# Taking the skip term of a graph layer from the split normalised rows in SBUF

**Trace summary.** One profiled execution on the slowest core, in us unless ns is written; L12 is line 12 of the kernel. 1 busy time (PEld: TensorE's weight loads), 2 busy tenths in 40 slices (PEclk: granted clock), 3 DMA queues, 4 the chain that ended last, 5 costly groups with the idle time before them and its releaser, 6 DMA issues.

```text
span 971.3 us, 14361 instructions
## 1 busy us (share of the span) xinstructions
PE 955.4 (98%) x4548; PEld 745.8 (77%) x4548; DVE 760.8 (78%) x1332; ACT 675.7 (70%) x847; POOL 376.5 (39%) x301
## 2 busy tenths in 40 slices
PE   8999999999999999999999999999999999999996
PEld 3458787878787877878787877787878878787995
DVE  5678788888888888979797979799988888565443
ACT  1267868787877787877778787878787777553442
POOL 7953032334343323323232323232333331556555
PEclk9999999999999999999999999999999999999998
DMA  9999999999999999999999999999999999345520
GB/s 350 402 364 369 347 327 363 325 372 333 388 343 391 352 363 335 360 339 350 342 346 344 354 352 336 359 335 347 335 372 342 310 324 331 124 127 158 153 59 25
DMA packets 96153, 304.69 MB, mean 314 GB/s; under 512 B 12368, under 2 KB 22480, under 8 KB 96080
## 3 DMA queue, kind: packets, MB, share of 16 engines
q1 hardware_dynamic: 89712, 287.54, 82.1%
q0 software_dynamic: 6224, 15.94, 4.4%
q10 hardware_dynamic: 144, 0.30, 0.1%
HBM read 289.67 MB, written 14.52 MB: 313 GB/s over the span
## 4 chain that ended last, share of the span: by engine, by line
PE 89%; POOL 5%; DVE 2%; issue 1%; DMA 1%; ACT 0%; DVEq 0%; POOLq 0%; SPq 0%; ACTq 0%
PE agg L849 47%; PE agg L854 23%; PE hb L889 9%; PE yb L972 3%; PE agg L972 2%; PE hb L925 2%; POOL rs L449 2%; POOL tmp L458 2%; PE tb L902 1%; PE tb L879 1%; POOL h_f L458 1%; PE lb L934 1%; DMA xb<-in_x 1%; POOL out_x L509 1%; POOL rs L446 0%
## 5 line engine op out<-in xcount | busy, mean ns | idle before, releaser
L619 DVE TENSOR_TENSOR a_lo<-raw,a_hi 128x1024 fp32r<-128x1024 f32 x480 | 571.8, 1222 | 93.6 <-ACT a_hi L522 92.2
L522 ACT ACTIVATE a_hi<-raw 128x1024 fp32r<-128x1024 f32 x480 | 506.6, 1060 | 143.9 <-PE agg L854 87.9
L849 PE MATMUL agg<-a_hi,xw_hi 128*128 128x512 f32 x960 | 386.5, 403 | 0.2 <-ACT a_hi L522 0.2
L849 PE MATMUL agg<-a_hi,xw_lo 128*128 128x512 f32 x960 | 380.7, 397 | 0.0
L854 PE MATMUL agg<-a_lo,xw_hi 128*128 128x512 f32 x960 | 302.6, 397 | 0.0
L849 PEld LDWEIGHTS agg<-a_hi,xw_hi 128*128 128x128 f32 x960 | 181.2, 189 | 53.5 <-issue 10.2
L854 PEld LDWEIGHTS agg<-a_lo,xw_hi 128*128 128x128 f32 x960 | 180.9, 189 | 44.3 <-DVE a_lo L619 0.4
L849 PEld LDWEIGHTS agg<-a_hi,xw_lo 128*128 128x128 f32 x960 | 181.0, 189 | 40.4
L502 POOL DMA_INDIRECT records<-rec,pos_b x64 | 102.3, 1598 | 256.8 <-DVE pos_b L808 242.2
L484 POOL TENSOR_TENSOR veps<-mv,eps 128x4 f32<-128x4 f32 x16 | 16.4, 1025 | 278.0 <-DVE mv L764 278.0
L489 POOL TENSOR_SCALAR rec<-rec,mv,rstd 128x128 f32<-128x128 f32 x32 | 86.1, 2692 | 1.7
(11 more groups left out here) (146 smaller groups left out, 770.8 us busy)
## 6 DMA issues: line engine op xcount, KB each, us to landing
raw<-in_adj SPq DMA_DIRECT2D x512, 512.0 KB, 5.6
raw<-records SPq DMA_DIRECT2D x43, 132.0 KB, 2.1
xb<-in_x SPq DMA_DIRECT2D x22, 256.0 KB, 6.6
recs<-records SPq DMA_DIRECT2D x28, 132.0 KB, 3.6
recs<-in_x SPq DMA_DIRECT2D x10, 256.0 KB, 7.4
wd<-in_Wd POOLq DMA_DIRECT2D x4, 512.0 KB, 7.6
records<-zrec SPq DMA_DIRECT2D x8, 132.0 KB
records<-rec,pos_b POOLq DMA_INDIRECT x64
```

The source lines that it names most:

```text
L522: nc.scalar.activation(a_hi[:, t % RING], raw[:, t % RAW], ACT.Copy).then_inc(adj_hi, 1)
L619: nc.vector.tensor_tensor(a_lo[:, t % RING], raw[:, t % RAW], a_hi[:, t % RING].bitcast(F32), ALU.subtract).then_inc(adj_lo, 1)
L849: nc.tensor.matmul(agg[B % 2][:], wt[:, j, :], a_hi[:, t % RING, q, :], start=(j == 0 and wt is xw_hi), stop=False)
```

**Starting point.**

- time, median of 3: 973.31 us (973.21 to 973.47)
- profiled execution: 973.15 us, span 971.3 us
- granted TensorE clock: 0.997 of full speed
- TensorE (PE) busy: 955.4 us, 98% of the span
- VectorE (DVE) busy: 760.8 us, 78%
- ScalarE (ACT) busy: 675.7 us, 70%
- GpSimd (POOL) busy: 376.5 us, 39%
- PE busy in 300 to 400 us: 100.00 us, DVE 85.60, ACT 79.24, DMA share 0.96 at 355 GB/s
- chain that ended last: PE 89%, POOL 5%, DVE 2%, issue 1%, DMA 1%
- waits of PE's weight loads for a_lo (L854): 0.4 us, once
- waits of ACT's rounding (L522) for loads of adj: 55.4 us, 117 times; for PE 87.9 us, 216 times
- loads of x for the skip term: 16 of 256 KB

**Task.**

```python
def _L0_gnn_ref(X, A_hat, w, W_agg):
    agg = jnp.matmul(jnp.matmul(A_hat, X), W_agg)
    agg = jax.nn.relu(agg)
    s = jax.nn.sigmoid(w)[:, None]
    return s * agg + (1.0 - s) * X

def _L0_ffn_ref(x, W1, b1, Wg, bg, Wd, bd):
    H = gelu(x @ W1 + b1)
    probs = softmax(H @ Wg + bg)
    e = argmax(probs)
    return probs[e] * (H @ Wd[e] + bd[e])      # the expert chosen for each row

x = x + _L0_gnn_ref(_layernorm(x), adj, w, W_agg)   # x1
x = x + _L0_ffn_ref(_layernorm(x), ...)
```

**Modification.** The second load of x and its waits are gone. As the normalised row times the deviation plus the mean is x, the skip term becomes (deviation + 1 - s) times the normalised row, plus the mean. ScalarE does it for the high half with the mean as bias (as many operations as before); the low half comes in through four multiply-adds on VectorE into `rec`, for tiles 0 and 1 in tick 5, for tiles 2 and 3 in tick 6, ahead of the addition that makes x1. The coefficients take three small operations, one a reciprocal, in place of four.

```diff
--- before.py
+++ after.py
@@ -80,7 +80,6 @@
 POOL_IDX = 12
 POOL_WD = 4 * CHUNKS
 POOL_PUT = 42
-SP_X = -12
 SP_ZERO = 45
 LATE = 16
 
@@ -304,7 +303,7 @@
         adj_lo = sem("adj_lo")
         adj_mm = sem("adj_mm")
 
-        xs_in = sem("xs_in")
+        x_lo_done = sem("x_lo_done")
         agg_out = sem("agg_out")
         relu_done = sem("relu_done")
         skip_done = sem("skip_done")
@@ -382,18 +381,9 @@
                     ahead += 1
                 for t in range(n * CPU, (n + 1) * CPU):
                     load(t)
-            last = max(n for n in range(UNITS) if n % XB == 0)
-            sp.wait_ge(su_xn, (last + 1) * 2)
-            sp.wait_ge(su_xn_pool, (last + 1) * 2)
-            nc.sync.dma_start(xb[:, 0], x[:, 0]).then_inc(xs_in, 16)
-
             for t in range(CHUNKS, END):
                 if t < TICKS:
                     load(t)
-                b = block_at(t, SP_X)
-                if b is not None and b >= 1:
-                    sp.wait_ge(x1_done, b)
-                    nc.sync.dma_start(xb[:, 0], x[:, b]).then_inc(xs_in, 16)
                 e = t - closed(PARTS - 1, SP_ZERO)
                 if 0 <= e < E:
                     if e == 0:
@@ -535,13 +525,14 @@
                     nc.scalar.activation(s, s, ACT.Sigmoid).then_inc(s_done, 1)
 
             def skip(b, k):
-                if k == 0:
-                    act.wait_ge(xs_in, 16 * (b + 1))
+
+                if k == 0 and b >= 1:
+                    act.wait_ge(x1_done, b)
                 i = b * TPB + k
-                nc.scalar.activation(xb[:, 0, k, :], xb[:, 0, k, :], ACT.Identity, bias=skip_b[:, i:i + 1],
+                nc.scalar.activation(xb[:, 0, k, :], xw_hi[:, i, :].bitcast(F32), ACT.Identity, bias=mv1[:, i, 0:1],
                                      scale=skip_a[:, i:i + 1]).then_inc(skip_done, 1)
 
-            act.wait_ge(su_skip, 4)
+            act.wait_ge(su_skip, 3)
             for k in range(TPB):
                 skip(0, k)
 
@@ -654,13 +645,9 @@
                 if n == UNITS:
                     dve.wait_ge(s_done, 1)
                     nc.vector.tensor_scalar(skip_a[:], s[:], -1.0, 1.0, ALU.mult, ALU.add).then_inc(su_skip, 1)
-                    dve.wait_ge(su_skip, 1)
-                    nc.vector.tensor_tensor(skip_a[:], skip_a[:], rs1[:], ALU.mult).then_inc(su_skip, 1)
+                    nc.vector.reciprocal(skip_b[:], rs1[:]).then_inc(su_skip, 1)
                     dve.wait_ge(su_skip, 2)
-                    nc.vector.scalar_tensor_tensor(skip_b[:], mv1[:, :, 0], -1.0, skip_a[:], ALU.mult, ALU.mult
-                                                   ).then_inc(su_skip, 1)
-                    dve.wait_ge(su_skip, 3)
-                    nc.vector.tensor_scalar(skip_a[:], skip_a[:], 1.0, None, ALU.add).then_inc(su_skip, 1)
+                    nc.vector.tensor_tensor(skip_a[:], skip_a[:], skip_b[:], ALU.add).then_inc(su_skip, 1)
 
             def bc(v):
                 return v[:].unsqueeze(2).to_broadcast([P, TPB, E])
@@ -745,10 +732,21 @@
             for t in range(CHUNKS, END):
                 if t < TICKS:
                     split(t)
+                for k in range(TPB):
+                    b = block_at(t, DVE_X1 - 1 + k // 2)
+                    if b is not None:
+
+                        if k == 0:
+                            dve.wait_ge(relu_done, b * (TPB - 1) + 2)
+                        if k == 2:
+                            dve.wait_ge(relu_done, (b + 1) * (TPB - 1))
+                            dve.wait_ge(tb_free, TB_N[(0, b)] + 1)
+                        i = b * TPB + k
+                        nc.vector.scalar_tensor_tensor(rec[:, b % 2, k, 0:C], xw_lo[:, i, :].bitcast(F32), skip_a[:, i:i + 1],
+                                                       rec[:, b % 2, k, 0:C], ALU.mult, ALU.add).then_inc(x_lo_done, 1)
                 b = block_at(t, DVE_X1)
                 if b is not None:
-                    dve.wait_ge(relu_done, (b + 1) * (TPB - 1))
-                    dve.wait_ge(tb_free, TB_N[(0, b)] + 1)
+                    dve.wait_ge(x_lo_done, (b + 1) * TPB)
                     dve.wait_ge(skip_done, (b + 1) * TPB)
                     nc.vector.tensor_tensor(rec[:, b % 2, :, 0:C], rec[:, b % 2, :, 0:C], xb[:, 0], ALU.add
                                             ).then_inc(x1_done, 1)
```

**Effect.** New time over old: 1.0044, so close to no change.

The changed kernel took 977.17 us (median of 6, 977.0 to 980.04), the kernel before 973.26 us beside it (median of 6, 973.0 to 973.57). The ratio is 1.0044, with a 95% interval of 1.0034 to 1.0054: 3.9 us slower. The profiled execution has a span of 975.2 us, against 971.3 us.

The account below looks back on a forecast made before the run. The prediction took TensorE to bound the kernel where the change acts. It added 6.7 us of stalls in fourteen blocks and 0.7 us in the tail to 973.3 us, giving 980.7 us, range 974.2 to 985.0.

Parts of the forecast that it names:

- TensorE bounds, and the loads of x are not on its path: Where the change acts TensorE is busy 100.00 of 100.00 us; not reading 4 MB of x does not shorten the path.
- The delay of x1: VectorE's four multiply-adds a block, 1.3 us less about 0.2 us of idle gap, end x1 about 1.15 us later.
- The slack from the split of adj behind the normalisation to its product: Split ends at 386.14, product starts at 386.92: 0.78 us, or about 0.55 us if the weight load must wait too.
- The stall: Delay of 1.15 us less the slack stalls TensorE 0.37 to 0.6 us a block, say 0.48; fourteen blocks: 6.7 us.
- All blocks taken as equal: Fourteen blocks were taken to have the same schedule and the same stall, 6.7 us together.
- the one behind it: Block 14, inside the expert work, was said to have more slack and lose nothing.
- The tail: Two tiles' multiply-adds fit VectorE's 7.05 us idle time; the other two tiles' follow the last relu, 0.7 us on the path.
- The start: The preparation at the start, one small operation fewer with a reciprocal among them, was said to be even.
- The rival of the forecast: Adjacency loads land earlier, slack exceeds 1.15 us in every block: 973 or 972.5 us; chances: within 0.2% 0.14, faster 0.07.

**Why the prediction was right in direction and range, and too high in its sum.**

The forecast was 980.7 us in a range of 974.2 to 985.0, and the time was 977.17 us, against 973.26 us before. The main cause of the 3.9 us is the one that it named: VectorE's four multiply-adds a block, placed ahead of x1, make the statistics, GpSimd's power and the normalisation later, and the split of adj queued behind the normalisation then comes too late for TensorE. Without the multiply-adds the kernel took 972.51 us, and the kernel before 972.86 us beside it. A stretch below is the 32 ticks in which one block of 512 rows is multiplied and the block in front of it is finished; a tick is one 512 KB load of adj and its six products.

1. **TensorE bounds, and the loads of x are not on its path.** This held in the ordinary blocks: with the loads gone and the multiply-adds left out, the ratio to before was 0.9995 (0.9986 to 1.0005). With 14 of the loads put back into the changed kernel it took 979.36 us where the changed kernel took 977.83 us beside it, but ordinary blocks showed no difference in the traces but for two single steps of +0.4 and -0.25 us; whether the loads cost tenths in the tightest places is open.

2. **The delay of x1 (the addition that ends a block's skip term), forecast as 1.15 us: four multiply-adds of 0.33 us, less 0.2 us of idle time that they fill.** It was 0.84 us. The multiply-adds start 0.26 us apart and not 0.33 us, which was an estimate from a row of single operations of 0.353 us; a duration is not a distance. The same holds for the gap: the splits around it start 0.33 us further apart than back to back (1.14 us), though the row shows 0.24 us idle. The first two multiply-adds cost 0.19 us net, the other two 0.65 us.

3. **The slack from the split of adj behind the normalisation to its product, forecast as 0.78 us, or 0.55 us if the weight load counts.** The first product had 0.73 us, near the higher one. Against the trace before, with TensorE's lag so far taken off, the weight load came 0.34 us late and this product only 0.11 us, so 0.23 us of a weight load's lateness cost it nothing; a late weight load started 0.05 us after the split's end, which is the rest of the 0.78 us. The Trainium skill, TensorE: Matmul & The Clock Gate, section Step-by-step: what each phase is for, says that the next tile's weights load while this tile's matmul runs; the trace agrees: before the change that weight load, 0.19 us long, started 0.23 us ahead of its product, together with the product in front of it.

4. **The stall, forecast as 0.48 us in each of 14 blocks, 6.7 us.** This is the step that failed, in its size. With 0.84 us of delay and 0.73 us of slack it was 0.11 us for the first product. The second product of the same tick, whose weights load behind the first ones, came 0.10 us later still, which the forecast had left out: together 0.21 us in each of 11 blocks, 2.3 us. (In a second execution nine of the eleven lost the same and two lost 0.56 and 0.47 us.)

5. **All blocks taken as equal.** Two are not. In the first block behind the first phase nothing was left of the slack before the change (the weight load started 0.05 us after the split's end and 0.09 us late, though its product kept its rhythm), and it lost 1.08 us, 0.82 us in a second execution. The multiply-adds are not all of that: in the kernel without them it still lost 0.52 us, behind a load of adj that ScalarE waited for. In the block where VectorE also makes the table of experts, VectorE was 1.55 us later and not 0.84 us, and it lost 1.03 us, and nothing without the multiply-adds. One block that the forecast counted among the 14 already overlaps with expert products and lost nothing, as the one behind it, which had been told rightly.

6. **The tail, forecast as 0.7 us.** x1 of the last block came 0.66 us later for TensorE, as forecast. Later in the tail 0.38 us came back (0.17 us in a second execution). As the kernel without the multiply-adds got the same 0.38 us back, with nothing lost in the tail before it, this is not a part of their cost. In the one trace with the loads of x put back it did not come, so the lighter traffic may be the cause; that is open.

7. **The start, forecast as even.** The changed kernel was 0.82 us ahead before its first changed operation, within the first 22 matmuls; another execution of it was 0.47 us ahead, and the kernel without the multiply-adds and the one with the loads put back not at all. As all of them run the same instructions up to there, that part does not come from the change, and it hid a part of the loss.

So 7.4 us were forecast and 3.9 us measured. The blocks gave 4.4 us in place of 6.7, the tail's step 0.66 us in place of 0.7, and 1.2 us came off at the start and late in the tail, where nothing had been forecast. That the sum is no further off is partly luck: the forecast for an ordinary block was more than double, and two blocks outside its picture made up 2.1 us.

That the place counts and not the work is shown twice. With the same multiply-adds two ticks ahead of x1, where VectorE idled 1.5 us, VectorE was as busy and the kernel took 974.03 us, and no ordinary block lost anything. With the normalisation one tick later, so that a split fills the 0.94 us wait for GpSimd, it took 973.38 us. With the multiply-adds doubled it took 994.97 us, and each ordinary block lost 1.25 us where it had lost 0.21 us.

The rival of the forecast, that adjacency loads land earlier and slack grows in every block, did not come: with the multiply-adds ScalarE waited longer for adjacency loads, 67.2 us against 55.4 us. That VectorE frees the buffers later is argued, not isolated; with the same work two ticks earlier the waits were 46.3 us. Without the multiply-adds ScalarE waited 39.3 us, but in an ordinary block of that kernel VectorE's splits stood exactly as far ahead of TensorE's products as before, and TensorE gained nothing.

**What to carry to other kernels.**

For work added to an engine off the bottleneck, follow the engine's queue from the new operation to the next thing that the bottleneck waits for, and take the smallest slack on the way; VectorE's busy share (80% here, whether the kernel took 974, 977 or 995 us) does not tell it. A wait on a third engine in an in-order queue passes a delay on in full: putting an independent piece of work in front of that wait, or the new work into an idle gap ahead of the chain, cost nothing and gave back nearly all. Look at the first block, and at blocks with extra work, by themselves: two of fifteen lost 2.1 us here, nearly as much as eleven ordinary ones together. And set the traces of the control runs against the first trace too: only that showed that 0.5 us of those 2.1 were there without the added work.

**What the runs showed of the hardware.**

- A 128x128 float32 multiply-add of VectorE has a duration of 0.35 us, and the next one starts 0.26 us after its start.
- A late weight load of TensorE (0.19 us long, in front of a 512-column product) cost the product only what went beyond 0.23 us, and then the second product of the pair another 0.10 us: 0.34 us late cost 0.11 and 0.10 us in the changed kernel, 0.88 us late cost 0.65 and 0.11 us with the multiply-adds doubled, and 0.12 us late cost nothing in either.
- GpSimd's two normalisations of 128x128 took 5.58 us in the changed kernel, where VectorE's normalisation had started 0.08 us before them, as many in the kernel before, and 2.37 us with the normalisation one tick later, where GpSimd started 0.04 us ahead; in all, 86.1 us against 43.4 us. The rows, changed kernel first (busy, mean ns | idle):

```profile
L479 POOL TENSOR_SCALAR rec<-rec,mv,rstd 128x128 f32<-128x128 f32 x32 | 86.1, 2692 | 1.7
```

```profile
L479 POOL TENSOR_SCALAR rec<-rec,mv,rstd 128x128 f32<-128x128 f32 x32 | 43.4, 1356 | 1.7
```

  The Trainium skill, SBUF — State Buffer, section Who interferes with whom, says that a VectorE instruction with two SBUF inputs contends with a GpSimd instruction that reads SBUF, and that the order of issue decides who blocks. These rows go that way; no run here isolated it, and GpSimd's spans are rough.
- In the kernel with doubled multiply-adds the same two took 9.15 us once, in stretch 9, and TensorE's transposes, which need them, waited 2.84 us and started 0.10 us after their end: there this slowness reached the path.
